# A state-space phase regrouped: products over two channel blocks at once, B and C in two fp32r parts, and work moved off VectorE

## What was changed

The scan buffers are laid out so that both blocks of a step are multiplied by one instruction each: `dbu` on GpSimd and `sc` on VectorE take 1024 elements with B and C broadcast, and the carried states are saved by one copy. B and C are held as two fp32r parts of 32 rows instead of three bf16 parts: ScalarE writes the rounded values, VectorE one subtraction. TensorE adds D times the convolution by two diagonal products at step 0. `finish` becomes two multiplications, and is placed behind the scans of step 0 of the next half. The normalisation goes to ScalarE, its small products to GpSimd; the last subtraction of delta and the product `du` go to GpSimd. Several pieces move to other steps, and VectorE takes the result of a sequence one step later.

```diff
+            if negate:
+                nc.vector.tensor_scalar(ln_nm[:, :], ln_mv[:, :, 0], -1.0, None, ALU.mult)
...
         HALF1 = [("bias", 0, 0, 0), ("h0", 0, 0, 1), ("h1", 0, 0, 1), ("g0", 0, 3, 4), ("g1", 0, 3, 4), ("c0", 0, 5, 6), ("c1", 0, 6, 7),
-                 ("silu", 0, 0, 8), ("ts", 0, 9, 10), ("bc", 0, 10, 11), ("split", 12, 0, 0), ("dt0", 0, 11, 12),
-                 ("dt1", 0, 12, 13), ("soft", 0, 0, 13), ("delta", 14, 0, 0)]
-        HALF0 = [("stats0", -6, 0, 0), ("rms0", -5, 0, 0), ("norm0", -4, -3, -2), ("stats1", -3, 0, 0), ("rms1", -2, 0, 0),
-                 ("norm1", -1, 0, 1), ("h0", 0, 2, 3), ("h1", 0, 2, 3), ("g0", 0, 4, 5), ("g1", 0, 4, 5), ("c0", 0, 6, 7),
-                 ("c1", 0, 7, 8), ("silu", 0, 0, 9), ("ts", 0, 10, 11), ("bc", 0, 11, 12), ("split", 13, 0, 0),
-                 ("dt0", 0, 12, 13), ("dt1", 0, 13, 13), ("soft", 0, 0, 13), ("delta", 14, 0, 0)]
-        RESULT_AT = 2
+                 ("silu", 0, 0, 8), ("ts", 0, 9, 10), ("bc", 0, 10, 11), ("split", 11, 0, 0), ("dt0", 0, 11, 12),
+                 ("dt1", 0, 12, 12), ("soft", 0, 0, 12), ("delta", 13, 0, 0)]
+        HALF0 = [("stats0", -8, 0, 0), ("xn0", 0, 0, -6), ("norm0", 0, -4, -3), ("stats1", -5, 0, 0), ("xn1", 0, 0, -3),
+                 ("norm1", 0, -2, -1), ("h0", 0, 0, 1), ("h1", 0, 0, 1), ("g0", 0, 3, 4), ("g1", 0, 3, 4), ("c0", 0, 5, 6),
+                 ("c1", 0, 6, 7), ("silu", 0, 0, 8), ("ts", 0, 9, 10), ("bc", 0, 10, 11), ("split", 11, 0, 0),
+                 ("dt0", 0, 11, 12), ("dt1", 0, 12, 12), ("soft", 0, 0, 12), ("delta", 13, 0, 0)]
+        RESULT_AT = {1: 3, 2: 2, 3: 2}
...
-                    if q == RESULT_AT and not is_first:
+                    if q == RESULT_AT[lane] and not is_first:
...
-                    if q == SSM_N - 1:
-                        finish(b, 0)
-                finish(b, 1)
...
+            finish(NB - 1, 1)
...
-                    ln_vector_stats(e, i + ln0, i)
...
+                    e.wait_ge(s_nb, i)
+                    ln_vector_stats(e, i + ln0, i, negate=True)
                 elif what == "split":
...
-                    if not started(b, half):
-                        e.wait_ge(s_bc, (c - 1) * SSM_N)
                     e.wait_ge(s_evac, evac_number(b, half, 7) + 1)
...
+                    lo = D["bc"][32:64, half, :]
+                    nc.vector.tensor_tensor(lo, PROD[1][32:64, :], lo.bitcast(FP32), ALU.subtract).then_inc(s_split, 1)
                 elif what == "delta":
                     if not started(b, half):
                         e.wait_ge(s_da, (c - 1) * UNITS + RING)
-                        e.wait_ge(s_dbu, (c - 1) * UNITS + RING)
...
+                        e.wait_ge(s_dbu, (c - 1) * SSM_N + 2)
...
                     delta = D["delta"][:, half, :, :]
                     e.wait_ge(s_soft, c * 8 + 6)
...
                     e.wait_ge(s_soft, c * 8 + 8)
                     nc.vector.scalar_tensor_tensor(delta, D["zb"][:, :, :], 0.0, D["lz"][:, :, :], ALU.max,
                                                    ALU.add).then_inc(s_delta, 1)
-                    e.wait_ge(s_delta, c * 3 + 2)
-                    nc.vector.tensor_tensor(delta, delta, D["ez"][:, :, :], ALU.subtract).then_inc(s_delta, 1)
-                    e.wait_ge(s_delta, c * 3 + 3)
-                    nc.vector.tensor_tensor(D["du"][:, half, :, :], D["delta"][:, half, :, :], D["cv"][:, half, :, :],
-                                            ALU.mult).then_inc(s_du, 1)
...
             def back(b, half, n):
-                c = b * 2 + half
+                c, k = b * 2 + half, n % 2
+                e.wait_ge(s_dbu, c * SSM_N + (n + 3))
                 for blk in range(2):
                     u = c * UNITS + (2 * n + blk)
...
-                    nc.vector.tensor_tensor_scan(D["st"][:, ring, :], DABANK[blk][:, :], D["dbu"][:, ring, :],
-                                                 last if half else 0.0, ALU.mult, ALU.add).then_inc(s_scan, 1)
...
+                    nc.vector.tensor_tensor_scan(D["st"][:, k, blk, :], DABANK[blk][:, :], D["dbu"][:, k, blk, :],
+                                                 D["last"][:, n, blk:blk + 1] if half else 0.0, ALU.mult,
+                                                 ALU.add).then_inc(s_scan, 1)
+                if n == 0 and half:
+                    finish(b, 0)
+                elif n == 0 and not started(b, half):
+                    finish(b - 1, 1)
+                e.wait_ge(s_scan, c * UNITS + (2 * n + 2 + RING))
+                if half == 0:
+                    nc.vector.tensor_copy(D["last"][:, n, :], D["st"][:, k, :, W - 1])
+                e.wait_ge(s_bc, c * SSM_N + (n + 1))
+                e.wait_ge(s_acc, c * UNITS + (2 * n + 2))
+                nc.vector.tensor_tensor(D["sc"][:, k, :, :], D["st"][:, k, :, :], CBANK[:, None, :].to_broadcast([P, 2, W]),
+                                        ALU.mult).then_inc(s_mult, 1)
...
             def finish(b, half):
                 c = b * 2 + half
...
                 if not first(b):
                     e.wait_ge(s_out, b * 2)
                 for blk in range(2):
-                    nc.vector.scalar_tensor_tensor(D["y2"][:, blk, :], D["cv"][:, half, blk, :], ssm_D[:, blk:blk + 1],
-                                                   YBANK[blk][:, :], ALU.mult, ALU.add).then_inc(s_y, 1)
-                e.wait_ge(s_y, c * 2 + 2)
-                nc.vector.tensor_tensor(D["yb"][:, :, half * W:(half + 1) * W], D["y2"][:, :, :], D["gs"][:, half, :, :],
-                                        ALU.mult).then_inc(s_y3, 1)
+                    nc.vector.tensor_tensor(D["yb"][:, blk, half * W:(half + 1) * W], YBANK[blk][:, :], D["gs"][:, half, blk, :],
+                                            ALU.mult).then_inc(s_y, 1)
...
+                    e.wait_ge(xn_ready, i + ln0)
                     ln_pool(e, i + ln0)
-                elif what[:-1] == "rms":
+                    ms, ms2 = D["ms"][:, :], D["ms2"][:, :]
+                    e.wait_ge(ln_rstd_done, i + (ln0 + 1))
+                    nc.gpsimd.tensor_tensor(ms, ln_rstd[:, :], ln_rstd[:, :], ALU.mult).then_inc(s_rms, 1)
+                    e.wait_ge(s_rms, i * 4 + 1)
+                    nc.gpsimd.tensor_tensor(ms, ms, ln_mv[:, :, 1], ALU.mult).then_inc(s_rms, 1)
+                    e.wait_ge(s_rms, i * 4 + 2)
+                    nc.gpsimd.tensor_tensor(ms, ms, D["eps"][:, :], ALU.add).then_inc(s_rms, 1)
                     e.wait_ge(s_rms, i * 4 + 3)
-                    nc.gpsimd.tensor_tensor(D["ms2"][:, :], D["ms"][:, :], minus_half[:, 0:SUP], ALU.pow).then_inc(s_rpow, 1)
+                    nc.gpsimd.tensor_tensor(ms2, ms, minus_half[:, 0:SUP], ALU.pow).then_inc(s_rpow, 1)
+                    e.wait_ge(s_rpow, i + 1)
+                    nc.gpsimd.tensor_tensor(ln_rstd[:, :], ln_rstd[:, :], ms2, ALU.mult).then_inc(s_rms, 1)
+                    e.wait_ge(s_rms, i * 4 + 4)
+                    nc.gpsimd.tensor_tensor(ln_nb[:, :], ln_nm[:, :], ln_rstd[:, :], ALU.mult).then_inc(s_nb, 1)
+                elif what == "delta":
+                    delta = D["delta"][:, half, :, :]
+                    e.wait_ge(s_delta, c * 3 + 2)
+                    nc.gpsimd.tensor_tensor(delta, delta, D["ez"][:, :, :], ALU.subtract).then_inc(s_delta, 1)
+                    e.wait_ge(s_delta, c * 3 + 3)
+                    nc.gpsimd.tensor_tensor(D["du"][:, half, :, :], delta, D["cv"][:, half, :, :], ALU.mult).then_inc(s_du, 1)
                 elif what == "bias":
...
                     e.wait_ge(xn_ready, b * 2 + (ln0 + 2))
...
                 if n == 0:
                     e.wait_ge(s_du, c + 1)
                 e.wait_ge(s_bs, c * SSM_N + (n + 1))
...
+                e.wait_ge(s_scan, c * UNITS + (2 * n + 2))
+                nc.gpsimd.tensor_tensor(D["dbu"][:, n % 2, :, :], D["du"][:, half, :, :],
+                                        D["bs"][:, n % 2, None, :].to_broadcast([P, 2, W]), ALU.mult).then_inc(s_dbu, 1)
...
+                last = nc.gpsimd.tensor_scalar(D["diagD"][:, blk, :], ident[:, :], ssm_D[:, blk:blk + 1], None, ALU.mult)
...
+                if what[:-1] == "xn":
+                    i = b * 2 + int(what[-1])
+                    e.wait_ge(s_nb, i + 1)
+                    e.wait_ge(xn_turned, i + ln0)
+                    for k in range(SUP):
+                        last = nc.scalar.activation(xn[:, k, :], X[:, bass.ds(i * SUP + k, 1), :], ACT.Identity,
+                                                    bias=ln_nb[:, k:k + 1], scale=ln_rstd[:, k:k + 1])
+                    last.then_inc(xn_ready, 1)
...
-                    nc.scalar.activation(D["v0"][:, :], PROD[1][0:96, :], ACT.Copy).then_inc(s_evac, 1)
+                    if not started(b, half):
+                        e.wait_ge(s_bc, (c - 1) * SSM_N)
+                    nc.scalar.activation(D["bc"][:, half, :], PROD[1][0:64, :], ACT.Copy).then_inc(s_evac, 1)
...
+                if k == 9:
```

(80 more changed lines are left out.)

11 lines of the change are left out of this document (3 added, 8 removed).

## The program it belongs to

```python
xn = x * rsqrt(mean(x * x, -1) + 1e-6) * norm_scale      # x is itself the layernorm of the residual
hidden, gate = split(xn @ in_w + in_b, 2, axis=-1)
conv = silu(sum(conv_w[k] * xp[:, k:k + T, :] for k in range(4)) + conv_b)
xpj = conv @ xproj_w                                     # 64 columns for ts, 16 for B, 16 for C
ts, Bm, Cm = xpj[..., :64], xpj[..., 64:80], xpj[..., 80:]
delta = softplus(ts @ dt_w + dt_b)
A = -exp(A_log)
# for each time t:
dA = exp(A[None] * d_t[:, :, None])
new = dA * state + d_t[:, :, None] * B_t[:, None, :] * h_t[:, :, None]      # h_t = conv at t
y = einsum("bin,bn->bi", new, C_t) + D * h_t
# ssm = y * silu(gate);  out = ssm @ out_w + out_b
```

## Where the time went without the edit

| | |
|---|---|
| median of the timed runs | 2877.22 us |
| the profiled execution, its time and its span | 2858.16 us, 2856.1 us |
| busy over the span: PE, DVE, ACT, POOL | 77%, 66%, 45%, 37% |
| first scan to last scan of the phase | 1174.3 to 1833.7 us |
| busy between 1130 and 1850 us (720 us): PE, DVE, ACT, POOL | 511.2, 589.4, 386.1, 344.5 us |
| granted TensorE clock in ten stretches of the phase | 0.73 in the first (1130 to 1174), then 0.83 to 0.91 |
| one scan of VectorE, from zero and from a carried state | 1214 ns and 1272 ns (medians) |
| one multiplication of VectorE by C, 128x512 | 673 ns (mean) |
| one normalisation of VectorE, 128x128, 8 per sequence | 585 ns (mean) |
| the five instructions of the split, per half | 4.7 us |

### Its profile

How to read it: one execution, slowest core, us unless ns; L and a number is a source line. 1 busy time by engine, 2 the same in 40 slices (tenths; PEclk the granted TensorE clock), 3 DMA queues, 4 the chain that set the end, 5 groups by cost and what they waited for, 6 DMA issues and landing times. The chain is left out here.

```text
span 2856.1 us, 32106 instructions
## 1 busy us (share of the span) xinstructions
PE 2188.0 (77%) x8557; PEld 1327.5 (46%) x8557; DVE 1873.4 (66%) x4201; ACT 1293.6 (45%) x2124; POOL 1053.4 (37%) x837
## 2 busy tenths in 40 slices
PE   2679898977889896667777677677785698868777
PEld 1446666655566664223233232345552355545554
DVE  4656666642666664697997978867774445547776
ACT  2135554521455554555564555345554233315554
POOL 2124444510344444454544544423332023223333
PEclk9779999957899998888898888888896589869899
DMA  4000000000000000000000000000000000000000
GB/s 126 1 0 1 0 1 0 1 1 0 1 1 0 0 1 1 0 0 1 1 1 0 0 0 0 0 1 0 0 0 0 0 1 0 0 1 1 1 1 30
DMA packets 12538, 12.54 MB, mean 4 GB/s; under 512 B 3159, under 2 KB 10739, under 8 KB 12403
## 3 DMA queue, kind: packets, MB, share of 16 engines
q1 hardware_dynamic: 12402, 11.10, 1.2%
HBM read 9.00 MB, written 2.10 MB: 4 GB/s over the span
## 5 line engine op out<-in xcount | busy, mean ns | idle before, releaser
L805 POOL TENSOR_TENSOR mlp_hl<-mlp_h,mlp_hh 128x512 fp32r<-128x512 f32 (+1 forms) x416 | 540.2, 1299 | 801.4 <-ACT mlp_hh L758 798.6
L758 ACT ACTIVATE mlp_hh<-mlp_h 128x512 fp32r<-128x512 f32 (+1 forms) x416 | 262.3, 631 | 441.0 <-PE bank L824 356.9
L1453 POOL TENSOR_TENSOR ssm_dbu<-ssm_du,ssm_bs 128x512 f32<-128x512 f32 x256 | 321.5, 1279 | 307.4 <-ACT ssm_bs L1526 207.7
L822 PE MATMUL bank<-mlp_xh,f_hi 128*128 128x512 f32 x800 | 357.8, 447 | 54.0 <-DVE mlp_t L696 35.9
L824 PE MATMUL bank<-mlp_xh,f_lo 128*128 128x512 f32 x800 | 332.6, 416 | 0.0
L823 PE MATMUL bank<-mlp_xl,f_hi 128*128 128x512 f32 x800 | 332.2, 415 | 0.0
L693 DVE SCALAR_TENSOR_TENSOR mlp_t<-bank,bu_sb,mlp_sil 128x512 f32<-128x512 f32 x256 | 191.5, 748 | 186.6 <-ACT mlp_sil L772 137.3
L1620 PE MATMUL bank<-ssm_sc,ident 128*128 128x512 f32 x512 | 275.8, 665 | 0.8 <-DVE ssm_sc L1392 0.8
L1535 ACT ACTIVATE bank<-ssm_delta,ssm_negA 128x512 f32<-128x512 f32 x256 | 173.5, 692 | 208.8 <-DVE ssm_st L1381 208.6
L822 PEld LDWEIGHTS bank<-mlp_xh,f_hi 128*128 128x128 f32 x800 | 159.4, 199 | 142.7 <-issue 49.2
L772 ACT ACTIVATE mlp_sil<-bank,bg_sb 128x512 f32<-128x512 f32 (+1 forms) x272 | 186.4, 685 | 78.8 <-PE bank L824 77.4
(11 more groups left out here) (412 smaller groups left out, 4103.1 us busy)
## 6 DMA issues: line engine op xcount, KB each, us to landing
X<-in_L_attn_a_x SPq DMA_DIRECT2D x4, 512.0 KB, 5.7
out<-X SPq DMA_DIRECT2D x4, 512.0 KB, 4.0
st<-in_L_ffn_w SPq DMA_DIRECT2D x3, 512.0 KB, 4.5
ssm_in_w<-in_L_attn_a_in_w SPq DMA_DIRECT2D x1, 256.0 KB
lin_qkv_w<-in_L_attn_a_qkv_w SPq DMA_DIRECT2D x1, 192.0 KB
lin_qkv_b<-in_L_attn_a_qkv_b SPq DMA_DIRECT2D x1, 192.0 KB
ssm_out_w<-in_L_attn_a_out_w SPq DMA_DIRECT2D x1, 128.0 KB
ssm_xbc<-in_L_attn_a_xproj_w SPq DMA_DIRECT2D x3, 32.0 KB
```

Source lines behind the costliest of these rows:

```text
L758: nc.scalar.activation(D["hh"][0:K, b, :], D["h"][0:K, b, :], ACT.Copy).then_inc(m_hh, 1)
L805: nc.gpsimd.tensor_tensor(D["hl"][0:K, b, :], D["h"][0:K, b, :], D["hh"][0:K, b, :].bitcast(FP32), ALU.subtract).then_inc(m_hl, 1)
L822: nc.tensor.matmul(dst, weights(k, q, 0), hi, start=start, stop=False)
L1453: nc.gpsimd.tensor_tensor(D["dbu"][:, (2 * n + blk) % RING, :], D["du"][:, half, blk, :], D["bs"][:, n % 2, :], ALU.mult).then_inc(s_dbu, 1)
```

## Measured

Slower: a run takes 1.0% more time than it did.

The changed kernel takes 2904.38 us (median of 4 runs, 2896.91 to 2914.86) where the kernel before took 2875.14 us: the ratio is 1.0103, with a 95% interval of 1.0066 to 1.0139. It is slower by 1%. The profiled execution took 2914.86 us, the longest of the four, its span 2912.9 us; that of the kernel before (2858.16 us) was shorter than all of its timed runs.

What follows compares the result with a forecast made beforehand. VectorE was taken to set the phase's pace; about 15 us saved per half, about half of it returning, left 7.5 us net per half, 60 us in all: 2817 us, 8 times in 10 between 2775 and 2857.

Steps and rivals of the forecast that it cites:

- The joined product by C saves little: VectorE's product by C over both blocks: little saving, as it now follows directly on the scan it depends on.
- Selection in fp32r and the D products leave TensorE fuller, but not first: TensorE in the phase: these additions lengthen its work, 511 us busy before, without making it the engine that sets the pace.
- About 15 us per half taken off VectorE's path: VectorE in each of 8 halves: split, du, delta's subtraction, normalisation, finish, D term, projection waits and copies sum to this.
- The waits for the output projection: VectorE's waits over 4 sequences, 7.6 us each: taking the result one step later hides some 3.6, 1.8 us per half.
- that of `finish`: VectorE's wait for TensorE, 15.7 us over 6 halves, 2.6 us each, was to be covered by scans.
- About half comes back at the joints: Where halves meet, new waits for softplus and GpSimd's chain return about half of 15 us, leaving 7.5 us net per half.
- The waits for the softplus and the split: VectorE before delta: with the old split no longer covering ScalarE's softplus, it stands about 4 us per half.
- The chain of subtraction, `du` and `dbu` on GpSimd: GpSimd before step 15: 7 us of work against about 3.7 us of one step, so about 3.5 us of new wait.
- VectorE as the pace: In the phase's 720 us VectorE is busy for 589, and the step rate follows its scans; TensorE is second at 511.
- The strongest way to the other side: GpSimd's in-order list holds scans and TensorE delays C: 17 us per half against 15 saved, 2893 us; slower had chance 0.09.

## Looking back

### Why the prediction was wrong

It forecast 2817 us (2775 to 2857); the changed kernel took 2904 us, 1% slower than before. The main cause of the loss is the joining of the products over both blocks: with `dbu`, the product by C and the copy of the carried state taken apart again, and all else left changed, the kernel ran at 0.9989 of the kernel before (0.9951 to 1.0027) instead of 1.0103 (1.0066 to 1.0139), and the stretch from the first scan of the phase to the last fell from 684.9 to 661.3 us (before: 659.4). The second cause is the selection in fp32r: with bf16 parts instead, the stretch fell by 15.0 us, and with both undone by 41.4 us, to 643.5.

- **"The joined product by C saves little"** was the step that failed most: joining was taken to be neutral: the joined `dbu` had no price, and fewer copies counted as a saving. Every step of the scan is a loop through four engines (selection on TensorE, copy on ScalarE, `dbu` on GpSimd, scan and product on VectorE, accumulation on TensorE). The first scan of a step could start after a product of 1279 ns, and now needs 2354 ns; the scans' wait for it went from 8.5 to 62.7 us, to 31.1 us with all products apart and to 24.8 us with `dbu` alone apart. The joined copy stands until GpSimd's product ends, up to 2.26 us for two elements, 37.6 us in all; two copies of one element took about 140 ns each. Taking apart `dbu` alone, or VectorE's products and copies alone, returned 16.8 and 17.8 us of the stretch, both 23.6.
- **"Selection in fp32r and the D products leave TensorE fuller, but not first"** failed for the selection. TensorE's busy time in the stretch rose from 477.5 to 563.7 us, above VectorE's 531.1. A pair of selections fills 0.66 us of TensorE where three bf16 parts filled 0.44, and in the steps with a convolution TensorE has no gap to give. With two bf16 parts the pair took 0.54 us, and the stretch was 15.0 us shorter with the products joined and 17.8 us with them apart. Weight loads of the selection took 192 and 203 ns on average in fp32r against 93 and 95 ns for the same 64 rows in bf16. The Trainium skill's page "TensorE: Matmul & The Clock Gate", section "Weight-path perf modes — Fast Weight Load (FWL) and DoubleRow", has a faster weight load for matrices of 128 weights that are not FP32; the trace agrees if fp32r counts as FP32 there. What the D products cost TensorE was not shown: put back on VectorE, the D term made the stretch 16.5 us longer, but there its gating was held beside GpSimd.
- **About 15 us per half taken off VectorE's path** was too much. In busy time the part-by-part sum was about 10.6 us per half; with the products apart VectorE is busy for 64.7 us less from first to last scan, 8.1 per half (the first half's preparation lies ahead of that stretch), but in the joined kernel only for 39.1. The waits for the output projection shrank by 14.4 us, as forecast (1.8 per half), that of `finish` by 11.0 us instead of about 20.
- **About half comes back at the joints** was near in sum, but not in its parts. The waits for the softplus and the split came to 33.6 us (forecast 4 us per half, 32). The chain of subtraction, `du` and `dbu` on GpSimd held the last step of the halves for 13.2 us (forecast 3.5 per half, 28), and the first scan of all for 7.3 us. That last wait lies in the lead-in, which grew by 6.0 us and was not in the sum.
- **VectorE as the pace.** Even with joining and fp32r selection undone the stretch was only 15.9 us shorter than before, against the 60 us forecast, although VectorE was busy for 64.9 us less. The other 49 us became waits: in the stretch those for softplus and split grew from 1.7 to 40.3 us, that for `dbu` from 8.5 to 31.1, for C from TensorE from 12.2 to 26.2 and for exp(A delta) from ScalarE from 21.0 to 28.7, while those for the output projection and of `finish` shrank by 24.7. VectorE's list alone was not the path.

The strongest way to the other side had named GpSimd's list, with `du` and the small normalisation products between the `dbu`, and a delayed C, with 2893 us. It was partly right: 32 of the 62.7 us of waiting for `dbu` lie right behind these products (13.2 and 7.3 us behind the subtraction and `du`, 11.6 us behind the normalisation), and the wait for C grew from 12.2 to 26.6 us. It did not name the joining, whose parting cut the wait behind the normalisation to 3.8 us but left 12.4 us at the last step.

What stays open: how the two halves of the joining share the 11 us they have in common; how much of the 0.66 us pair is due to the narrower matrix (64 rows for 96) and how much to fp32r; and what the subtraction, `du` and the normalisation cost on GpSimd, since no run moved them back.

### What to carry to other kernels

Two instructions joined into one save a little on their engine (here 2354 ns instead of twice 1279) but hand over everything at the end of the longer one: where another engine waits for the first half, count the loop, not the engine. Taking work off the busiest engine shortens a step only as far as the next link has slack; read that from the slots of the in-order list (here TensorE's, without a gap in the steps with a convolution) before forecasting. And an engine that receives work can hold its neighbour's instructions (here a copy of two elements for up to 2.26 us), so look at the longest, not only the median, of small instructions.

### What the runs showed of the hardware

VectorE's two-element copy (fp32, SBUF to SBUF) took 168 to 2259 ns: where it met a product of GpSimd it ended with that product. A one-element copy never took over 155 ns, in the run with the same joined product on GpSimd too. VectorE's product of two SBUF tensors of 1024 elements took 3.16 us beside GpSimd, where the same gating took 1225 ns in the kernel before; a product with one input in PSUM was not held (1218 ns mean). The Trainium skill's "GPSIMD Engine Reference", section "Specifications", says that GpSimd shares its SBUF interfaces with VectorE, with contention for instructions in a two-port mode or with two SBUF inputs. The product of two SBUF tensors agrees; whether the two-element copy ran in a two-port mode, and the one-element copy not, no run shows.

After a selection with 64 rows the next fp32 product of TensorE began 0.31 to 0.32 us later, in bf16 as in fp32r; after one with 96 rows, 0.21 to 0.22 us (1463.26 to 1463.47 and 1468.84 to 1469.06 in the kernel before). No run isolated this.
